# An output projection moved into the last rounds of a cross attention, and two operations moved in a self attention

### What is the reference?

```python
# second cross attention: 8 batches x 64 rows, 16 heads of 16, 1601 keys
att = softmax(einsum('blhd,bmhd->blmh', q, k) * scale, axis=2)
out = einsum('blmh,bmhd->blhd', att, v).reshape(b, l, d)
x = x + einsum('bld,ed->ble', out, Wo) + bo
# last self attention
x_norm = layernorm(x, gamma, beta)
q, k = l2_normalize(x_norm @ w_q), l2_normalize(x_norm @ w_k)
v = x @ w_v
gate_q = 0.25 + 0.75 * sigmoid(einsum('bhtd,d->bht', q, g_q))
gate_k = 0.25 + 0.75 * sigmoid(einsum('bhtd,d->bht', k, g_k))
modulation = (0.5 + 0.5 * tanh((q @ k - 0.27) * 15)) * gate_q * gate_k
x = x + (modulation @ v) @ w_o + b_o
```

### Which lines change?

The projection's block is gone. Its matmuls for tiles 0, 1 and 2 stand in the cross attention's last body, in rounds 16 and 17, each in place of one group of 7 filler matmuls; tile 3 stands behind the last round, followed by 8 filler matmuls. VectorE's four adds stand behind its last round. They use PSUM banks of the scores and one bank of the filler. In the self attention GpSimd's addition of the output bias to x waits for the gate weights' sum (`wg_done`) instead of the normalized x (`x2_done`), and ScalarE loads the sigmoid table before it copies out turned tile 1, and runs the gates before it copies out turned tile 2.

```diff
--- before.py
+++ after.py
@@ -1308,12 +1308,13 @@
         pU = pUF[:, 0:65]
         pF = [pK[:, 1 - n, BANK - NQ:BANK] for n in range(KC)]
         pN = pE[:, 1, P:P + P // 2].bitcast(BF16)
+        pX = [pS[:, BANK * n:BANK * n + D] for n in range(TT - 1)] + [pK[:, 1, 0:D]]
         (kv_mm, kv_hi, kv_lo, s_mm, mx_done, neg_hi, neg_done, turned, shifted, e_mm, exp_done, low_done, av_done,
          rinv_done, u_done, f_mm, f_done) = (sem("x1_" + n) for n in (
              "kv_mm", "kv_hi", "kv_lo", "s_mm", "mx_done", "neg_hi", "neg_done", "turned", "shifted", "e_mm", "exp_done", "low_done",
              "av_done", "rinv_done", "u_done", "f_mm", "f_done"))
-        q_mm, q_done, qch_done, qcl_done, cleared, ones_in, biased = (
-            sem("x1_" + n) for n in ("q_mm", "q_done", "qch_done", "qcl_done", "cleared", "ones_in", "biased"))
+        q_mm, q_done, qch_done, qcl_done, cleared, ones_in, biased, x_mm, x_done = (
+            sem("x1_" + n) for n in ("q_mm", "q_done", "qch_done", "qcl_done", "cleared", "ones_in", "biased", "x_mm", "x_done"))
         ks_in = [sem(f"x1_ks_in{p}") for p in range(PAIRS)]
         qs_in = [sem(f"x1_qs_in{j}") for j in range(4)]
         parity = m.small[:, SMALL["parity"]:SMALL["parity"] + 2]
@@ -1530,7 +1531,18 @@
                                 pe.wait_ge(f_done, 1 + (B - 1) * KC)
                             if t == T2 + 2 and half == 0:
                                 pe.wait_ge(f_done, 1 + (B - 1) * KC + 1)
-                            keep_busy(pe, m, pK[:, 0 if 14 <= t < T2 + 2 else 1, :], 7)
+                            if t >= T2 and (t, half) < (T2 + 1, 1):
+                                project_rows(2 * (t - T2) + half)
+                            else:
+                                keep_busy(pe, m, pK[:, 0 if 14 <= t < T2 + 2 else 1, :], 7)
+
+                    def project_rows(n):
+
+                        pe.wait_ge(f_done, 1 + 2 * (n + 1) * KC)
+                        for c in range(KC):
+                            mm = pe.matmul(pX[n], oT[:, c, P * n:P * n + P], m.late["x1_wo"][:, c, :], start=(c == 0),
+                                           stop=(c == KC - 1))
+                        mm.then_inc(x_mm, 1)
 
                     for t in range(T2 + 3 if last else T2):
                         now, before = t < T2, least + 1 <= t <= T2
@@ -1557,6 +1569,9 @@
                         beside_piece(t, 1)
                         if now:
                             turn_maximum(t)
+                    if last:
+                        project_rows(TT - 1)
+                        keep_busy(pe, m, pE[:, 0, :], 8)
 
                 for i in range(4):
                     piece(0, 0, i, RING[i], 4)
@@ -1743,6 +1758,10 @@
                 for i in range(4, NP):
                     piece(0, 0, i, RING[i % 5])
                 bodies(body)
+                dve.wait_ge(biased, 1)
+                for n in range(TT):
+                    dve.wait_ge(x_mm, n + 1)
+                    dve.tensor_tensor(m.x[:, n, :], m.x[:, n, :], pX[n], ALU.add).then_inc(x_done, 1)
 
 
 def l1x(nc, m, d, c0):
@@ -1752,7 +1771,6 @@
         oT = sb("x1_oT", [P, KC, TOK])
         c0.hl.append(Parts(sb, "x1_ctx1", False))
         l1x_tiles(nc, m, d, c0, oT)
-        project(nc, m, "xp", oT, m.late["x1_wo"])
 
 
 MAGIC = 1.5 * 2 ** 23
@@ -1943,11 +1961,11 @@
                     square(TT - 1)
                     turned_out(0)
                     root(TT - 1)
+                    act.activation(warm[:, :], m.one, ACT.Sigmoid).then_inc(sig_done, 1)
                     turned_out(1)
-                    act.activation(warm[:, :], m.one, ACT.Sigmoid).then_inc(sig_done, 1)
-                    turned_out(2)
                     act.wait_ge(gg_done, 1)
                     act.activation(gates[:, :, :], gg[:, :, :], ACT.Sigmoid).then_inc(sig_done, 1)
+                    turned_out(2)
                     turned_out(3)
                     act.wait_ge(vg_done, 1)
                     for t in range(TT):
@@ -2027,7 +2045,7 @@
                     for c in range(KC):
                         pool.tensor_tensor(wgt[:, c, :], m.late["a1_wqk"][:, c, :], g, ALU.mult).then_inc(wgt_done, 1)
                     pool.tensor_copy(w.idb[:, :], m.ident[:, :]).then_inc(w.id_done, 1)
-                    pool.wait_ge(x2_done, TT)
+                    pool.wait_ge(wg_done, 1)
                     pool.tensor_tensor(m.x[:, :, :], m.x[:, :, :], m.late["a1_bo"][:, :].unsqueeze(1).broadcast_to([P, TT, D]),
                                        ALU.add).then_inc(biased, 1)
                     v4 = by_head(vg[:, :, :], H)
```

### Where does the old version spend its time?

One profiled execution on the slowest core, in us unless ns is written; L12 is line 12 of the kernel. 1 busy time (PEld: TensorE's weight loads), 2 busy tenths in 40 slices (PEclk: granted clock), 3 DMA queues, 4 the chain that ended last, 5 costly groups with the idle time before them and its releaser, 6 DMA issues. The chain is left out here.

```text
span 1035.0 us, 24635 instructions
## 1 busy us (share of the span) xinstructions
PE 959.9 (93%) x9944; PEld 673.7 (65%) x9949; DVE 629.5 (61%) x1344; ACT 561.2 (54%) x790; POOL 651.1 (63%) x384
## 2 busy tenths in 40 slices
PE   5779999999999999999998988699999999999987
PEld 2247776777777777777556655477777767776564
DVE  4734444444444444443477576488888888765676
ACT  4644444444444444443452626577787787642656
POOL 4247877787878787874031845489889988773000
PEclk9999999999999999999999999899999999999999
DMA  9269999999999999885400226655455443202000
GB/s 317 77 112 197 189 188 196 181 196 200 192 196 193 191 193 199 148 148 99 178 2 2 64 65 143 148 131 164 104 136 129 113 103 74 67 2 87 1 2 21
DMA packets 270463, 133.14 MB, mean 129 GB/s; under 512 B 249824, under 2 KB 251376, under 8 KB 269168
## 3 DMA queue, kind: packets, MB, share of 16 engines
q1 hardware_dynamic: 270352, 131.59, 58.7%
HBM read 48.94 MB, written 0.52 MB: 48 GB/s over the span
## 5 line engine op out<-in xcount | busy, mean ns | idle before, releaser
L442 POOL TENSOR_TENSOR pl<-prob,ph 128x1604 bf16<-128x1604 f32 x64 | 206.6, 3227 | 109.7 <-ACT ph L617 109.7
L1402 POOL TENSOR_TENSOR x_low<-x_prob 128x1024 bf16<-128x1024 f32 (+1 forms) x128 | 198.7, 1573 | 59.9 <-ACT x_prob L1608 58.7
L610 ACT ACTIVATE prob<-pS,nmax 128x1604 f32<-128x1604 f32 x64 | 102.3, 1598 | 212.7 <-DVE nmax L669 209.4
L535 PE MATMUL pU<-ctx_nh,pth 128*128 128x192 bf16 (+1 forms) x832 | 204.7, 246 | 3.6 <-DMA ptl<-pl 3.4
L535 PE MATMUL pU<-ctx_nh,ptl 128*128 128x192 bf16 (+1 forms) x832 | 204.5, 246 | 0.0
L535 PE MATMUL pU<-ctx_nl,pth 128*128 128x192 bf16 (+1 forms) x832 | 204.4, 246 | 0.0
L646 DVE TENSOR_REDUCE mx<-pS 128x1 f32<-128x802 f32 x128 | 127.1, 993 | 88.9 <-PE pS L515 51.3
L507 PE MATMUL pS<-ctx_ah,qu 128*128 128x400 bf16 (+1 forms) x512 | 151.8, 338 | 9.5 <-ACT prob L610 6.1
L658 DVE TENSOR_SCALAR u<-pU,rinv 128x192 bf16<-128x192 f32 x64 | 26.7, 418 | 135.1 <-issue 131.1
L617 ACT ACTIVATE ph<-prob 128x1604 bf16<-128x1604 f32 x64 | 98.6, 1540 | 6.2 <-ACT prob L610 0.4
L507 PEld LDWEIGHTS pS<-ctx_ah,qu 128*128 128x128 bf16 x512 | 50.1, 98 | 63.5 <-issue 22.7
(11 more groups left out here) (428 smaller groups left out, 2231.7 us busy)
## 6 DMA issues: line engine op xcount, KB each, us to landing
x_ks<-x_kh SPq DMA_DIRECT2D x128, 100.1 KB, 2.2
stN<-in_ctxn SPq DMA_DIRECT2D x24, 288.0 KB, 3.7
x_ks<-x_kl SPq DMA_DIRECT2D x64, 100.1 KB, 2.2
x_stA<-in_ctxT SPq DMA_DIRECT2D x8, 800.5 KB, 5.1
x_stB<-in_ctxT SPq DMA_DIRECT2D x16, 400.2 KB, 5.5
stA<-in_ctxT SPq DMA_DIRECT2D x8, 400.5 KB, 4.4
stA<-in_ctxT SPq DMA_DIRECT2D x8, 400.0 KB, 3.9
stN<-in_ctxn SPq DMA_DIRECT2D x8, 384.0 KB, 3.7
```

The lines of the kernel that those rows point to most:

```text
L442: pool.tensor_tensor(pl[:, k, 0:M0], prob[:, k, :], ph[:, k, 0:M0], ALU.subtract).then_inc(lo_done, 1)
L535: mm = pe.matmul(pU[:, 0:DC], pr[0:w, k, n, :], cx[0:w, n, :], start=(n == 0 and a == 0), stop=(n == MC - 1 and a == 2))
L610: act.activation(prob[:, k, :].rearrange("p (n c) -> p n c", n=4), banks[:, :, 0:KW], ACT.Exp, bias=nmax[:, k:k + 1], scale=SCALE, accum_o ...
L1402: pool.tensor_tensor(low[:, k, chunks, :], prob[:, k, chunks, :], high_bits(k, chunks), ALU.subtract).then_inc(low_done, 1)
```

### How fast was the old version?

| what | value |
|---|---|
| median of 3 runs | 1036.11 us (1036.08 to 1038.3) |
| the profiled execution's own time, and its span | 1036.75 us, 1035.0 us |
| TensorE, VectorE, ScalarE, GpSimd busy | 93%, 61%, 54%, 63% of the span |
| projection, its adds and filler: first matmul to the next block's first instruction | 939.65 to 944.46 us |
| self attention's preparation: first instruction to the next block's first | 944.46 to 970.38 us |
| last of the four feed-forward weight transfers | issued at 945.79 us, 6.3 us to landing |
| VectorE's first reduction of those weights | starts at 952.98 us |

### What was predicted before the run?

TensorE is busy for 93% of the span, but a chain of short hand-overs between stages bounds the changed part. 2.9 + 2.4 = 5.3 us off 1036.1, taken as 1031.0 us, range 1029.3 to 1033.5.

### What happened to the run time?

The kernel now needs 0.57% less time.

The kernel takes 1031.39 us (median of 6 runs, 1026.82 to 1034.28) against 1037.02 us before (median of 6, 1036.08 to 1039.41). The ratio is 0.9943, with a 95% interval of 0.9925 to 0.9961: between 4.0 and 7.8 us less, some 5.9 us at the ratio itself. The profiled execution after is the slowest of its six, 1034.28 us with a span of 1032.5 us, so spans alone would show only 2.5 us. The work has to be compared stretch by stretch. Behind the ratios of the experiments stand the ordinary executions alone: two of the kernel before, at 1117.5 and 1601.75 us, and one of a changed kernel, at 1923.51 us, are in none of them.

A forecast was written before the change was run, and what follows sets the result against it.

The forecast's parts named there:

- Projection: Cross attention's end: three of four output projection tiles run in the last rounds, border goes; 2.9 us off the path.
- GpSimd's addition: Self attention's preparation: with the bias addition later, VectorE's chain to the gate product moves up 0.9 us, TensorE gains 0.6.
- Sigmoid: Self attention's gates: with the table loaded earlier they directly follow the gate product; 1.5 us more, 2.4 with the 0.9.
- the forecast's slower way: Moved addition stretches VectorE reductions by 2.36 us, fp32 tiles delay last rounds 4 us: 1037.5 us; slower: chance 0.03.

### Why was the prediction right in its total, and which steps missed?

The main cause of the 5.9 us (ratio 0.9943, 0.9925 to 0.9961) is the two stretches that the change rewrites. From the exponents of round 16, near the cross attention's end, to the self attention's first instruction the kernel went from 12.66 to 9.73 us, and the self attention's preparation from 25.92 to 23.76: 2.93 + 2.16 = 5.1 us. It was forecast as 2.9 + 2.4 = 5.3 us, and 1031.0 us for a measured 1031.39. That the totals lie so close is partly luck. The forecast went from 1036.1 us, and the kernel before took 1037.02 in the executions beside the change; some 0.8 us of the head stage behind came in addition in the profiled executions, unforeseen; and single executions of the changed kernel lie between 1026.82 and 1034.28 us.

**Projection, 2.9 us forecast, 2.93 measured.** The step said that three of four tiles leave the path because TensorE ran filler or waited for GpSimd there. With only this part of the change made, the stretch took 9.73 us. With all four tiles put behind the last round it took 12.13 us, so 2.40 us are the overlap and 0.53 us the block that is gone. The forecast had 2.77 for three quarters of 3.69 us, 0.30 for the border and 0.1 back, which is 2.97 and was written as 2.9. Behind the last round the three tiles take 945.40 - 942.81 = 2.59 us, not 2.77, and giving up the block is worth 0.53, not 0.30: two errors of some 0.2 us cancel. The cost inside the rounds was put at 0.1 us; from the exponents of round 16 to the last scaled output VectorE needs 936.82 - 931.81 = 5.01 us before and 939.53 - 934.33 = 5.20 after, so 0.2. All of it is the third tile. Up to the end of TensorE's wait for GpSimd both kernels need 3.14 us (934.95 - 931.81 and 937.47 - 934.33), so TensorE's waits there (0.35 us for ScalarE and 0.57 for GpSimd before, 0.20 and 0.38 after) take up the first two; behind them there is none, and its next group of values starts 1.20 us later before and 1.39 us later after the change.

**GpSimd's addition, 0.9 us forecast for VectorE's chain, 0.7 measured: the term that was mis-sized.** The step said that GpSimd's addition of the output bias held up a tiny VectorE operation, and that with the addition later VectorE would be held by the feed-forward weights' landing instead. The mechanism held. Moved alone, the addition let the operation on 4 elements a partition fall from 2.34 to 0.16 us and shortened the preparation by 0.8 us. TensorE's projections came 0.7 us sooner, counted from the stage's first instruction (951.38 - 944.47 = 6.91 us, then 950.25 - 944.06 = 6.19), against 0.6 forecast. But VectorE's next work waits for the last feed-forward weights, and that reduction began 6.46 us after their last issue (945.38 to 951.84), not 6.3: the landing took 6.4 us in this execution, where it took 6.3 in that of the kernel before. So it moved up from 8.51 to 7.78 us behind the stage's start, and the gate product from 19.30 to 18.60: 0.7 us.

**Sigmoid, 1.5 us forecast, 1.46 measured.** The step said that the gates wait for their table load and a copy, 1.5 us longer than for their input. With ScalarE's order changed alone the preparation took 24.46 us instead of 25.92; the gates then run 0.03 us behind the gate product. The two parts together took 2.16 us off, not the 2.4 of the forecast, almost all of the shortfall being the 0.9 that was 0.7.

**What would have made it slower did not come.** GpSimd's addition does not stretch the reduction that it meets, 2.29 us beside it and 2.27 without, and the fp32 tiles cost the last rounds 0.2 us, where the forecast's slower way had 4 us, a figure that it gave no working for: TensorE still waits for GpSimd there, 0.38 us where it waited 0.57. The Trainium skill, SBUF — State Buffer, "Who interferes with whom", calls the port pair that VectorE and GpSimd share an exclusive lock: a VectorE instruction with two SBUF inputs contends for it with a GpSimd instruction that reads SBUF, and one with a single SBUF input, outside the two-port modes, does not. The rows agree: the operation on 4 elements a partition has two inputs in SBUF, started 0.04 us behind GpSimd's addition and ended with it; the reduction has one and was left alone.

**The step that is missing: TensorE's clock behind the changed stages.** The prediction let everything behind the preparation move up unchanged. The head stage went from 19.83 to 19.04 us. It opens with 18 filler matmuls, whose results nobody uses; they took 3.78 us before, at a granted clock of 0.57 over the stage's first 4 us, and 2.12 us after, at 1.00. TensorE had been idle for 2.33 us ahead of them before and 1.00 us after, since its filler now ends nearer to the border. With filler taken out of the changed kernel the idle time was 2.31 us again and the slow opening came back, 3.79 us. With filler put into the old kernel it was 1.03 us, and the opening took 2.13 us. Over eight profiled kernels the opening was slow in three of four with 2.3 us of idle time, in none of four with 1.1 us or less. That is one execution of each kernel, and the clock was at its higher level (1.00) in the 26 us ahead of the opening in all eight. So a longer idle time here seems to make the fall likelier, which eight executions support and don't settle; it doesn't force it, as the kernel with only the projection changed shows (2.33 us idle, opening 2.13 us). The price is some 0.9 us of the head stage: 19.35 to 19.96 us in the three executions with a slow opening and a fall at the stage's end, 18.53 to 19.04 in the four that have the latter alone, 19.71 against 18.80 in the mean. In the kernel's time this isn't shown: the changed kernel with less filler has a ratio of 0.9951 (0.9928 to 0.9973) to the kernel before, and that interval overlaps the change's own, 0.9925 to 0.9961.

**Probably not the change's doing.** The profiled execution after lost 2.52 us ahead of round 16 and 0.86 us in the feed-forward layer. The projection changed alone, with the same program ahead of round 16, reached it at 931.89 us, like before's 931.81, and eight kernels spread from 929.76 to 935.43 us there. The four with the new cross attention lie 2.0 us higher in the mean (933.90 against 931.87 us), which these eight can't tell from chance. Against a loss there speak the kernels' times: by their ratios those four gained 5.9, 4.1, 5.1 and 4.2 us, and their two changed stretches give 5.1, 2.9, 5.1 and 2.6. The 0.86 us go with a granted clock of 0.83 over ten microseconds of the feed-forward layer, which none of the seven other traces shows. Differences between executions go with the granted clock: over 29 executions of the kernel before, timed beside four of the changed kernels, the time falls as the mean granted clock rises (correlation -0.84; 1041.73 us at 0.975, 1029.76 us at 0.992). Why the clock falls in one execution and not in another was not tried; neither was it settled how often the clock falls in the feed-forward layer after the change, with one profile of that kernel.

### What carries over to other kernels?

Work that is due at a border is cheap where the engine runs filler or waits for a slower one: three fp32 tiles cost 0.2 us in the last rounds and 2.6 us behind them. Look for tiny operations with an absurd duration: 2.34 us for 4 elements a partition named the engine in the way, and the cure was to let that engine run beside a kind of operation that it doesn't hold up. When a stage shrinks, check which other wait takes over (here the weights' landing left 0.7 of the 2.2 us that the small operation lost), and how long TensorE idles at the border behind it. Where the executions of one kernel differ by more than the change brings, compare stretches between fixed instructions, not spans.

### What did the runs show of the hardware that was not expected?

- An idle time of 2.31 to 2.34 us at a border was followed by the lower clock in three of four executions, of 0.88 to 1.06 us in none of four. The Trainium skill, TensorE: Matmul & The Clock Gate, "What's actually happening", describes a gate that looks at TensorE's recent activity on a beat of its own, whatever the kernel's start. The one exception, 2.33 us of idle time and no fall, would fit that; no run here shows the beat.
- A fall cost about 1 us each time: the head stage took 17.85 us with none, 18.53 to 19.04 with one at its end, 19.35 to 19.96 with one at its opening as well, so 0.7 to 1.2 us for the first and 0.9 in the mean for the second; the feed-forward layer took 44.6 to 44.8 us with none and 45.64 with one.
- GpSimd's tensor_tensor keeps its time, 2.35 us against 2.36, whether it overlaps a reduction of VectorE or holds up a tensor_tensor.
